# Rank products moved to the end of TensorE's step, smaller last routing groups, and three experts' weights loaded later on Sync

## The chip, the cores and the metric

One core of a Trainium2 chip. Its engines are named as in the profile: PE (TensorE; PEld is its weight load), DVE (VectorE), ACT (ScalarE), POOL (GpSimd) and SP (Sync, which only issues transfers). Each engine works through a queue of its own in program order and waits on semaphores. The metric is the device time of one launch in microseconds.

## The reference

A Mamba-2 layer (state-space duality form) with residual and layer norm, then a mixture of eight experts, of which each row uses one, again with residual and layer norm. Two sequences of 2048 rows, 256 wide, all in float32:

```python
x = L0_attn_u                                              # [2, 2048, 256]
x = _layernorm(x + _L0_attn_ref(x, ...), axis=-1)          # Mamba-2: 8 heads of 64, state 128
x = _layernorm(x + _L0_ffn_ref(x, ...), axis=-1)

def _L0_ffn_ref(hidden_states, Wr, W1, b1, W2, b2):
    ...
    router_logits = x @ Wr
    router_probs = jax.nn.softmax(router_logits, axis=-1)
    expert_idx = jnp.argmax(router_probs, axis=-1)
    p_max = jnp.max(router_probs, axis=-1, keepdims=True)
    def expert_mlp(w1, bb1, w2, bb2):
        h = jax.nn.gelu(x @ w1 + bb1, approximate=False)
        return h @ w2 + bb2
    ...
    out = p_max * next_states
```

## The kernel before

The 4096 rows are cut into 32 chunks of 128 (`NC`), which alternate between the two sequences. After a set-up phase, `mamba_steps` runs steps t = 0 to 38 (`NC + LAG`). Every engine has its own `step(t, par)`, written out in one block per engine, and the chunks are pipelined through the steps: in step t PE does the channel products of chunk t (`channels`, L590), the segment sums, the transposes of x, the transpose of B with the product CB and the z product of chunk t-1 (L688, L697, L702 and L703, L709), the output product of chunk t-4 (`out_product`, L649), the Y products of chunk t-2 (`y_products`, L662 and L665), the transposes of y of chunk t-3 (L726) and the state product of chunk t-2 (L736). From t = 32 on (no chunk t any more) the Y products stand ahead of the output product.

VectorE does in step t: the first half of the convolution's taps of chunk t (L1024), the masking of CB and the product with the decay of chunk t-1 (L1040, L1046), the second half of the taps, x times dt (L1054), then the Y steps of chunk t-2 and the residual of chunk t-4 interleaved (L1063 to L1092), then the state (L1097). GpSimd builds masks and scales, normalizes, and takes part in the routing. ScalarE does the activations and copies out of PSUM.

Routing goes by groups of chunks, `GROUPS`: seven groups of four, then one of three and one of one. Group g with last chunk lo+n-1 passes through these places, where `due(t, k)` names the groups with lo+n+k = t:

- in step lo+n+4, at the end of DVE's step: the picks (L1117 to L1135): logits times the reciprocal deviation from POOL's normalization (L492 to L497), the maximum, the one-hot choice and running counts `before`;
- in step lo+n+5, on PE behind `channels` (L677, L678): the rank product, whose result (`ranks`) says how many rows ahead of each row chose the same expert. It is written to bank 3, which the output product uses too (L646 makes the output product wait until DVE has read the ranks);
- in the same step on DVE: ranks times one-hot (L1035, behind the first taps), and at the end of the step four small operations that give the slot number and the probability (L1103 to L1109);
- from then on, on POOL at the end of steps that `sorted_in` gives: one indirect store for each chunk (L504), which puts row number and probability of its 128 rows into `slots` in HBM, a list sorted by expert. Chunk 24 is stored in step 34, chunks 25 to 27 in step 35, 28 to 30 in step 36, 31 in step 37.

When all stores have landed, SP loads the first eight blocks' entries (L432). On that POOL waits; it then gathers the rows of block after block (L534), and PE, ACT and DVE run 39 blocks of up to 128 rows, one expert each (`bstep`; L769 first product, L781 second). Blocks 0 to 7 belong to experts 0 to 7; for a later block the expert is looked up in a table that DVE computes at the start. DVE copies each block's first weights one block ahead (L1198).

The weights of the eight experts stay in SBUF, 2 MB each in two halves. Experts 0 to 4 and half of 5 are loaded early; the other half of 5, and 6 and 7, lie where the Mamba stage has its buffers, and ACT issues their five loads in steps 35 and 36 as these buffers come free (L852 to L863, by way of L360 and L362).

Of the kernel before, what the change touches and what calls it, by code (L numbers as in the profile page):

```python
# [15 lines left out]
P = 128  # L16
# [16 lines left out]
RING = 4  # L33
# [34 lines left out]
GROUPS = [(lo, 4) for lo in range(0, NC - 4, 4)] + [(NC - 4, 3), (NC - 1, 1)]  # L68
# [14 lines left out]
def sorted_in(t):  # L83

    steps = {lo + j: min(lo + n + 6 + j, max(lo + n + 5, NC + 3)) for lo, n in GROUPS for j in range(n)}
    return [c for c in range(NC) if steps[c] == t]
# [30 lines left out]
def on(c):  # L117

    return 0 <= c < NC
# [19 lines left out]
def build(nc, u, in_proj_w, conv_w, conv_b, dt_bias, a_log, d_param, norm_w, out_proj_w,  # L139
# [4 lines left out]
    with ctx:  # L144
# [240 lines left out]
        def _(sp):  # L385
# [45 lines left out]
            sp.wait_ge(s_slots, 16 * NC)  # L431
            sp.dma_start(entries[:, 0:STATIC, :], slots.rearrange("(e s) x -> s e x", e=NE)[0:P, :, :]).then_inc(g_static, 16)  # L432

# [121 lines left out]
        def _(pe):  # L555
# [83 lines left out]
            def out_product(t, par):  # L639
                c, p = t - 4, par  # L640
                if on(c):


                    wait(pe, q_yte, c + 1)
                    wait(pe, q_r, 4 * (c - 1) + 2)
                    for g in due(t, 5):  # L646
                        wait(pe, r_place, PLACE * g + 1)
                    for k in range(KI):
                        mm = pe.matmul(bank[3][:, 0:D + NE], yT[:, k, :], w_out[:, k, :], start=(k == 0), stop=(k == KI - 1))  # L649
                    mm.then_inc(q_op, 1)  # L650
# [17 lines left out]
            def step(t, par):  # L668
                if t > 0:
                    channels(t, par)  # L670
                for g in due(t, 5):
                    n = GROUPS[g][1]

                    wait(pe, q_r, 4 * min(t - 5, NC - 1) + 2)
                    wait(pe, r_pick, picks(g + 1))
                    ranks = bank[3][:, 0:n * NE]
                    pe.matmul(ranks, masks[:, M_LT, :], flat(onehot[:, 0:n, :]), start=True, stop=False)  # L677
                    pe.matmul(ranks, ones, flat(before[g % 2][:, 0:n, :]), start=False, stop=True).then_inc(r_rank, 1)  # L678
                c, p = t - 1, 1 - par
                if on(c):  # L680
# [20 lines left out]
                    wait(pe, q_cbm, c)  # L701
                    pe.transpose(bank[7][:, 0:P], xs[p][:, XD_TILES, :], ident)  # L702
# [26 lines left out]
                if on(c):  # L729

                    wait(pe, q_xdd, c + 1)
                    wait(pe, q_be, c + 1)
                    wait(pe, q_xdt, min(c + 2, NC))
                    wait(pe, q_xte, min(c + 2, NC))
                    wait(pe, q_s, c)
                    pe.matmul(bank[4][:, :], b_sb[p], xdd[p].rearrange("p h d -> p (h d)"),  # L736
                              start=True, stop=True).then_inc(q_st, 1)
            mamba_steps(step)
# [49 lines left out]
        def _(act):  # L788
# [51 lines left out]
            def step(t, par):  # L840
# [11 lines left out]
                if t == NC + 3:  # L852


                    act.wait_ge(s_ures[(NC - 1) % RING], 16 * NC // RING)
                    act.wait_ge(q_inz, NC)
                    expert_dma(act, s_late[5], 5, (1,))
                    act.wait_ge(q_yv, 4 * NC)
                    act.wait_ge(q_s, NC)
                    expert_dma(act, s_late[6], 6)  # L860
                if t == NC + 4:
                    act.wait_ge(q_sq, NC)
                    expert_dma(act, s_late[7], 7)  # L863
# [86 lines left out]
        def _(dve):  # L950
# [65 lines left out]
            def step(t, par):  # L1016
                def taps(c, p, n):
# [81 lines left out]
                for g in due(t, 5):  # L1099
                    lo, n = GROUPS[g]  # L1100

                    wait(dve, r_exp, g + 1)
                    dve.tensor_reduce(total[:, 0:n], ex[:, 0:n, :], AX, ALU.add).then_inc(r_place, 1)  # L1103
                    wait(dve, r_place, PLACE * g + 1)
                    dve.tensor_reduce(slot_f[:, 0:n], placed[:, 0:n, :], AX, ALU.add).then_inc(r_place, 1)
                    wait(dve, r_place, PLACE * g + 2)
                    dve.reciprocal(pairs[:, lo:lo + n, 1], total[:, 0:n]).then_inc(r_place, 1)
                    wait(dve, r_place, PLACE * g + 3)
                    dve.tensor_copy(slot_i[:, lo:lo + n], slot_f[:, 0:n]).then_inc(r_place, 1)  # L1109
                for g in due(t, 4):  # L1110
                    lo, n = GROUPS[g]
                    cs = slice(lo, lo + n)
                    over = lambda v: v.unsqueeze(2).broadcast_to([P, n, NE])

                    wait(dve, q_rstd, 3 * (lo + n))
                    wait(dve, r_place, PLACE * g)
                    dve.tensor_tensor(lt[:, 0:n, :], logits[:, cs, :], over(rstd[:, cs]), ALU.mult).then_inc(r_pick, 1)  # L1117
                    wait(dve, r_pick, picks(g) + 1)
                    dve.tensor_reduce(top[:, 0:n], lt[:, 0:n, :], AX, ALU.max).then_inc(r_pick, 1)
                    wait(dve, r_pick, picks(g) + 2)  # L1120
                    dve.tensor_tensor(lt[:, 0:n, :], lt[:, 0:n, :], over(top[:, 0:n]), ALU.subtract).then_inc(r_pick, 1)

                    wait(dve, r_pick, picks(g) + 3)
                    dve.scalar_tensor_tensor(out=first[:, 0:n, :], in0=lt[:, 0:n, :], scalar=0.0,
                                             in1=prio.unsqueeze(1).broadcast_to([P, n, NE]), op0=ALU.is_equal,
                                             op1=ALU.mult).then_inc(r_pick, 1)
                    wait(dve, r_pick, picks(g) + 4)
                    dve.tensor_reduce(low[:, 0:n], first[:, 0:n, :], AX, ALU.max).then_inc(r_pick, 1)
                    wait(dve, r_pick, picks(g) + 5)
                    wait(dve, r_rank, g)  # L1130
                    dve.tensor_tensor(onehot[:, 0:n, :], first[:, 0:n, :], over(low[:, 0:n]), ALU.is_equal).then_inc(r_pick, 1)
                    for j in range(n):
                        q, nxt = (g % 2, j + 1) if j + 1 < n else (1 - g % 2, 0)
                        wait(dve, r_pick, picks(g) + PICK + j)
                        dve.tensor_tensor(before[q][:, nxt, :], before[g % 2][:, j, :], onehot[:, j, :], ALU.add  # L1135
                                          ).then_inc(r_pick, 1)
# [123 lines left out]
```

## Time and profile before

| | us |
|---|---|
| median of 3 runs | 808.58 (807.02 to 809.51) |
| the profiled execution | 810.18 |
| its span | 808.4 |
| TensorE's mean granted clock, share of 2.4 GHz | 0.951 |
| busy: PE / PEld / DVE / ACT / POOL | 713.4 / 587.1 / 535.5 / 429.1 / 505.1 |
| chain that ended last, by engine | PE 60%, DVE 5%, issue 4%, POOL 3%, DMA 3% |

The page cuts the span into 40 slices of 20.2 us. PE is busy nine tenths in most of them; in the 23rd to 25th, from 444 to 505 us, it falls to 6, 3 and 0 tenths: this is the passage from the Mamba stage to the experts. All times in views are microseconds from the start of the span. In a timeline, a row gives start, duration (of xN instructions, merged), engine, line, operation and tiles, and in brackets the idle time before it and what ended it. "SPq" and "ACTq" are issues of transfers.

### The profile page before, as it was taken

How to read it: one execution, taken by the hardware profiler on the slowest of the kernel's cores; microseconds unless marked ns; L12 is line 12 of the kernel's file. 1: busy time of each engine (PE TensorE's matmuls, PEld its weight loads, DVE VectorE, ACT ScalarE, POOL GpSimd, SP SyncE). 2: the span in 40 equal slices, each digit the busy share in tenths (PEclk: the TensorE clock that was granted, in tenths of full speed). 3: DMA queues.
4: the chain of work that ended last, by engine and by line, in shares of the span. 5: the costliest groups of instructions: out<-in, count | busy, mean ns of one | idle time of the engine just before them, and what ended most of it. 6: DMA issues, size and time to landing. Idle time of an engine off the chain costs nothing.

```text
span 808.4 us, 15277 instructions
## 1 busy us (share of the span) xinstructions
PE 713.4 (88%) x5126; PEld 587.1 (73%) x5126; DVE 535.5 (66%) x1479; ACT 429.1 (53%) x998; POOL 505.1 (62%) x552
## 2 busy tenths in 40 slices
PE   6967999899898999989988630899999999999992
PEld 5854777577676776767766420899999999999992
DVE  1367999989998998999989561144544445444441
ACT  1238788678786886867867320333333333333330
POOL 1015678679787896977969460356666666666531
PEclk9989999999999999999999875799999999999997
DMA  8326200000101310012001075111111101111100
GB/s 284 121 93 229 96 21 21 28 14 27 25 16 28 119 27 22 20 28 67 27 21 22 27 208 72 40 40 33 35 39 41 35 27 41 39 40 34 31 6 0
DMA packets 33870, 43.28 MB, mean 54 GB/s; under 512 B 7709, under 2 KB 28961, under 8 KB 33666
## 3 DMA queue, kind: packets, MB, share of 16 engines
q10 hardware_dynamic: 10496, 16.78, 7.1%
q1 hardware_dynamic: 17538, 16.15, 6.9%
q0 software_dynamic: 5760, 9.38, 4.0%
q8 instruction: 43, 0.70, 0.4%
q14 instruction: 33, 0.27, 0.2%
HBM read 33.60 MB, written 9.60 MB: 53 GB/s over the span
## 4 chain that ended last, share of the span: by engine, by line
PE 60%; DVE 5%; issue 4%; POOL 3%; DMA 3%; POOLq 0%; ACTq 0%; ACT 0%; DVEq 0%
PE bank L769 18%; PE bank L781 17%; PE bank L649 4%; PE bank L590 4%; PE bank L709 4%; PE bank L662 3%; PE bank L665 3%; PE bank L688 2%; DMA slots<-arena 2%; PE bank L736 1%; PE bank L697 1%; PE bank L754 1%; POOL one_pass L472 1%; DVE arena L1135 1%; DVE arena L1097 1%
## 5 line engine op out<-in xcount | busy, mean ns | idle before, releaser
L1024 DVE SCALAR_TENSOR_TENSOR arena<-bank,arena 128x128 f32<-128x128 f32 x576 | 154.2, 343 | 7.3 <-ACT arena L818 7.0
L472 POOL TENSOR_TENSOR one_pass<-arena 128x1024 fp32r<-128x1024 f32 x64 | 119.9, 1892 | 51.7 <-ACT arena L834 51.7
L769 PE MATMUL bank<-arena 128*128 128x128 f32 x1248 | 148.1, 277 | 0.0
L769 PEld LDWEIGHTS bank<-arena 128*128 128x128 f32 x1248 | 145.0, 194 | 0.1
L781 PE MATMUL bank<-arena 128*128 (+1 forms) x624 | 141.0, 379 | 0.0
L943 ACT ACTIVATE arena<-bank,arena 128x128 f32<-128x128 f32 x312 | 89.1, 370 | 84.5 <-PE bank L769 84.5
L781 PEld LDWEIGHTS bank<-arena 128*128 128x128 f32 x624 | 115.7, 190 | 14.1
L590 PEld LDWEIGHTS bank<-arena 128*128 128x128 f32 x768 | 94.1, 195 | 21.8 <-issue 18.3
L590 PE MATMUL bank<-arena 128*128 128x131 f32 x768 | 95.0, 281 | 6.2 <-DVE arena L1024 6.2
L1209 DVE TENSOR_TENSOR arena<-bank,arena 128x256 f32<-128x256 f32 x39 | 16.6, 426 | 101.2 <-PE bank L781 101.2
L935 ACT COPY arena<-bank 128x256 f32<-128x256 f32 x39 | 14.6, 374 | 120.5 <-PE bank L754 120.5
L1198 DVE COPY arena<-arena 128x2048 f32 (+1 forms) x39 | 49.5, 1270 | 37.0 <-PE bank L769 27.0
L818 ACT ACTIVATE arena<-bank,arena 128x128 f32<-128x128 f32 x192 | 70.3, 457 | 4.4 <-PE bank L590 4.1
L462 POOL TENSOR_TENSOR arena<-arena 128x512 f32<-128x512 f32 x32 | 33.4, 1042 | 55.2 <-ACT arena L893 54.9
L649 PEld LDWEIGHTS bank<-arena 128*128 128x128 f32 x256 | 48.6, 190 | 24.9 <-issue 15.3
L649 PE MATMUL bank<-arena 128*128 128x264 f32 x256 | 62.7, 386 | 2.2 <-ACT arena L916 2.2
L709 PE MATMUL bank<-arena 128*128 128x512 f32 x128 | 63.8, 622 | 0.0
L534 POOL DMA_INDIRECT arena<-x_rows,arena x39 | 44.6, 1144 | 29.9 <-DMA arena<-slots 18.5
L547 POOL TENSOR_SCALAR arena<-arena 128x1 f32<-128x1 f32 x39 | 8.9, 229 | 85.3 <-DVE arena L1218 85.3
L525 POOL DMA_INDIRECT arena<-slots,arena x31 | 53.3, 1720 | 5.9 <-issue 5.9
L916 ACT COPY arena<-bank 128x512 f32<-128x512 f32 x32 | 18.7, 585 | 70.2 <-PE bank L726 70.2
L540 POOL DMA_INDIRECT out<-arena x39 | 42.0, 1077 | 17.9 <-issue 11.6
(161 smaller groups left out, 1296.8 us busy)
## 6 DMA issues: line engine op xcount, KB each, us to landing
arena<-in_L_ffn_W ACTq DMA_DIRECT2D x16, 1024.0 KB, 7.6
arena<-in_L_attn_u SPq DMA_DIRECT2D x16, 256.0 KB, 5.8
arena<-in_L_attn_u SPq DMA_DIRECT2D x32, 128.0 KB, 3.7
x_rows<-arena SPq DMA_DIRECT2D x32, 128.0 KB, 1.9
arena<-in_L_attn_in_proj_w SPq DMA_DIRECT2D x1, 1280.0 KB, 9.6
arena<-in_L_ffn_b SPq DMA_DIRECT2D x1, 1024.0 KB, 6.7
arena<-x_rows,arena POOLq DMA_INDIRECT x39, 2.8
out<-arena POOLq DMA_INDIRECT x39, 2.5
```

The lines of the kernel that those rows point to most:

```text
L472: pool.tensor_tensor(ub[part], heads(values_, c, P), masks[:, M_LE, :].unsqueeze(1) .broadcast_to([P, NH, P]), ALU.mult).then_inc(q_ub, 1)
L525: pool.indirect_dma_start(entries[:, c, :], None, slots, bass.IndirectOffsetOnAxis(ap=idx_i[:, c - STATIC:c - STATIC + 1], axis=0), bounds ...
L534: pool.indirect_dma_start(xg[c % ROWS], None, x1_rows[:, :], entry(c), bounds_check=limit_in, oob_is_err=False).then_inc(g_x[c % ROWS], 16)
L590: mm = pe.matmul(conv_in(m, 0, HALO + P), w_in[:, k, lo:lo + P], u_cols(c, k, 0, HALO + P), start=(k == 0), stop=(k == KD - 1))
L649: mm = pe.matmul(bank[3][:, 0:D + NE], yT[:, k, :], w_out[:, k, :], start=(k == 0), stop=(k == KI - 1))
L709: mm = pe.matmul(bank[2][:, :], u_cols(c, k, HALO, P), w_in[:, k, 0:DI], start=(k == 0), stop=(k == KD - 1))
L769: mm = pe.matmul(bank[(1, 6)[p] + m // 4][:, (m % 4) * P:(m % 4 + 1) * P], w1_cur[p][:, k, m * P:(m + 1) * P], xgT[p][:, k, :], start=(k = ...
L781: mm = pe.matmul(bank[3 + p][:, 0:D], hT[p][:, k, :], w2_sb[:, e, k, :] .rearrange("p o d -> p (o d)"), start=(k == 0), stop=(k == KF - 1))
L818: mm = act.activation(cv[p][:, m, :], conv_in(m, HALO, P), ACT.Identity, bias=cb_sb[:, m:m + 1], scale=cw_sb[:, m, HALO:TAPS])
L943: mm = act.activation(hT[p][:, m, :], bank[(1, 6)[p] + n][:, (m % 4) * P:(m % 4 + 1) * P], ACT.Gelu, bias=b1_cur[p][:, m:m + 1])
L1024: dve.scalar_tensor_tensor(out=cv[p][:, m, :], in0=conv_in(m, k, P), scalar=cw_sb[:, m, k:k + 1], in1=cv[p][:, m, :], op0=ALU.mult, op1=AL ...
L1198: dve.tensor_copy(w1_cur[p].rearrange("p k f -> p (k f)"), w1_sb[:, expert[c], :, :] .rearrange("p o k f -> p (o k f)")).then_inc(g_cur, 1)
```

## The change

Five things change.

- The groups: the last four chunks are groups of two, one and one instead of three and one.
- PE's rank product is written to bank 7, the bank of B and CB, instead of bank 3, and stands at the end of PE's step while t < 32 and at its start from t = 32 on. The transpose of B in the step behind it waits for DVE's reading of the ranks; the output product no longer does.
- DVE's place and pick operations stand together in `route()`: at the end of the step while t < 32, at its start from t = 32 on.
- `sorted_in`: groups whose last chunk is 27 or later are stored in the step of their rank product. Chunks 24 to 27 are stored in step 33, 28 and 29 in step 35, 30 in step 36, 31 in step 37.
- The five late loads leave ACT. SP issues them behind the load of the entries, when the fourth gather has landed.

```diff
-GROUPS = [(lo, 4) for lo in range(0, NC - 4, 4)] + [(NC - 4, 3), (NC - 1, 1)]
+GROUPS = [(lo, 4) for lo in range(0, NC - 4, 4)] + [(NC - 4, 2), (NC - 2, 1), (NC - 1, 1)]
...
-    steps = {lo + j: min(lo + n + 6 + j, max(lo + n + 5, NC + 3)) for lo, n in GROUPS for j in range(n)}
+    steps = {lo + j: lo + n + 5 + (j + 1 if lo + n < NC - 4 else 0) for lo, n in GROUPS for j in range(n)}
...
             sp.wait_ge(s_slots, 16 * NC)
+            mamba_done(sp)
             sp.dma_start(entries[:, 0:STATIC, :], slots.rearrange("(e s) x -> s e x", e=NE)[0:P, :, :]).then_inc(g_static, 16)
+            sp.wait_ge(g_x[AHEAD - 1], 16)
+            sp.wait_ge(q_y, NC)
+            sp.wait_ge(q_yv, 4 * NC)
+            expert_dma(sp, s_late[5], 5, (1,))
+            expert_dma(sp, s_late[6], 6)
+            expert_dma(sp, s_late[7], 7)
...
                     wait(pe, q_yte, c + 1)
                     wait(pe, q_r, 4 * (c - 1) + 2)
-                    for g in due(t, 5):
-                        wait(pe, r_place, PLACE * g + 1)
...
             def step(t, par):
+                def rank_products():
+                    for g in due(t, 5):
+                        n = GROUPS[g][1]
+
+                        wait(pe, r_pick, picks(g + 1))
+                        wait(pe, q_be, min(t, NC))
+                        wait(pe, q_cbm, min(t, NC))
+                        wait(pe, r_place, PLACE * (g - 1) + 1)
+                        ranks = bank[7][:, 0:n * NE]
+                        pe.matmul(ranks, masks[:, M_LT, :], flat(onehot[:, 0:n, :]), start=True, stop=False)
+                        pe.matmul(ranks, ones, flat(before[g % 2][:, 0:n, :]), start=False, stop=True).then_inc(r_rank, 1)
+
+                if t >= NC:
+                    rank_products()
                 if t > 0:
                     channels(t, par)
-                for g in due(t, 5):
-                    n = GROUPS[g][1]
-
-                    wait(pe, q_r, 4 * min(t - 5, NC - 1) + 2)
-                    wait(pe, r_pick, picks(g + 1))
-                    ranks = bank[3][:, 0:n * NE]
-                    pe.matmul(ranks, masks[:, M_LT, :], flat(onehot[:, 0:n, :]), start=True, stop=False)
-                    pe.matmul(ranks, ones, flat(before[g % 2][:, 0:n, :]), start=False, stop=True).then_inc(r_rank, 1)
...
                     wait(pe, q_be, c)
                     wait(pe, q_cbm, c)
+                    for g in due(t, 6):
+                        wait(pe, r_place, PLACE * g + 1)
                     pe.transpose(bank[7][:, 0:P], xs[p][:, XD_TILES, :], ident)
...
+                if t < NC:
+                    rank_products()
...
-                if t == NC + 3:
-
-
-                    act.wait_ge(s_ures[(NC - 1) % RING], 16 * NC // RING)
-                    act.wait_ge(q_inz, NC)
-                    expert_dma(act, s_late[5], 5, (1,))
-                    act.wait_ge(q_yv, 4 * NC)
-                    act.wait_ge(q_s, NC)
-                    expert_dma(act, s_late[6], 6)
-                if t == NC + 4:
-                    act.wait_ge(q_sq, NC)
-                    expert_dma(act, s_late[7], 7)
...
+                def route():
+                    for g in due(t, 5):
...
+                    for g in due(t, 4):
...
+                if t >= NC:
+                    route()
                 if on(t):
                     taps(t, par, 0)
-                for g in due(t, 5):
-                    n = GROUPS[g][1]
-
-                    wait(dve, r_rank, g + 1)
-                    ranks = bank[3][:, 0:n * NE].rearrange("p (c e) -> p c e", e=NE)
-                    dve.tensor_tensor(placed[:, 0:n, :], ranks, onehot[:, 0:n, :], ALU.mult).then_inc(r_place, 1)
...
+                if t < NC:
+                    route()
```

The operations inside `route()` are those of before, in the order ranks times one-hot, the four place operations, then the picks.

## Rows read from the trace of the kernel before

**Rows 1.** Windows: length, busy us (instructions) PE, PEld, DVE, ACT, POOL, clock, transfers' share, GB/s
```profile
199.35:214.06 14.71, 12.00 (x93) 9.02 (x92) 13.13 (x42) 9.59 (x21) 10.92 (x13) 1.00 0.08 19
366.66:400.92 34.26, 34.26 (x262) 25.50 (x261) 33.89 (x98) 28.66 (x58) 29.06 (x31) 1.00 0.20 55
400.92:417.44 16.52, 13.68 (x93) 9.98 (x91) 13.26 (x43) 9.82 (x21) 12.56 (x15) 0.90 0.09 17
```
**Rows 2.** Timeline, two steps with a rank product
```profile
204.90 0.38 PE L677 MATMUL bank<-arena 128*128 128x32 f32 x2 [2.71 <-DVE arena L1135]
...
404.32 0.18 DVE L1117 TENSOR_TENSOR arena<-arena 128x32 f32<-128x32 f32 x1
...
405.67 0.78 DVE L1135 TENSOR_TENSOR arena<-arena 128x8 f32<-128x8 f32 x4
...
406.37 2.41 DVE L1024 SCALAR_TENSOR_TENSOR arena<-bank,arena 128x128 f32<-128x128 f32 x9
...
406.60 0.38 PE L677 MATMUL bank<-arena 128*128 128x32 f32 x2 [2.84 <-DVE arena L1135]
```
**Rows 3.** Timeline, end of a step with place operations, and a step without routing
```profile
369.55 0.18 DVE L1103 TENSOR_REDUCE arena<-arena 128x4 f32<-128x32 f32 x1
...
369.94 2.41 DVE L1024 SCALAR_TENSOR_TENSOR arena<-bank,arena 128x128 f32<-128x128 f32 x9
...
384.23 1.29 DVE L1046 TENSOR_TENSOR arena<-bank,arena 128x512 f32<-128x512 f32 x2
...
386.11 1.15 PE L662 MATMUL bank<-arena 128*64 128x64 f32 x32
```
**Rows 4.** Timeline, steps 32 and 33
```profile
444.62 0.27 POOL L497 TENSOR_SCALAR arena<-arena 128x1 f32<-128x1 f32 x1
...
446.43 1.05 POOL L462 TENSOR_TENSOR arena<-arena 128x512 f32<-128x512 f32 x1
...
446.55 1.15 PE L662 MATMUL bank<-arena 128*64 128x64 f32 x32
...
455.32 2.47 DVE L1135 TENSOR_TENSOR arena<-arena 128x8 f32<-128x8 f32 x4
...
456.10 1.05 POOL L478 TENSOR_TENSOR arena<-arena 128x512 f32<-128x512 f32 x1
...
457.94 0.61 PE L677 MATMUL bank<-arena 128*128 128x32 f32 x2 [6.09 <-DVE arena L1135]
```
**Rows 5.** Timeline of the last stores, and last the landing times of line L504
```profile
469.16 1.08 POOL L504 DMA_INDIRECT slots<-arena  x1 [0.40 <-DVE arena L1072]
...
479.67 0.97 POOL L504 DMA_INDIRECT slots<-arena  x1 [0.30 <-issue]
...
480.17 0.15 DVE L1109 CAST arena<-arena 128x1 int32<-128x1 f32 x1
...
480.65 1.23 DVE L1198 COPY arena<-arena 128x2048 f32<-128x2048 f32 x1 [0.33 <-DVE arena L1109]
480.95 2.26 POOL L504 DMA_INDIRECT slots<-arena  x1 [0.30 <-issue]
...
DMA to landing us min/median/max: 3.5/5.1/14.6
```
**Rows 6.** The chain that ended last, in order of time: start, us, what
```profile
484.79 14.64 DMA slots<-arena
...
499.45 3.94 DMA arena<-slots
...
515.38 3.57 PE bank L769 x32
...
522.63 3.58 PE bank L769 x32
```
**Rows 7.** Windows (columns as rows 1) while late loads run; timeline of the last load's issue
```profile
475.00:480.00 5.00, 1.59 (x8) 1.45 (x8) 2.63 (x19) 2.41 (x5) 3.62 (x5) 0.65 1.07 324
...
473.53 1.61 ACTq L362 DMA_DIRECT2D arena<-in_L_ffn_W  x1
```

More of the change, by code:

```diff
@@ L1016, in step @@
             def step(t, par):
+                def route():
+                    for g in due(t, 5):
+                        lo, n = GROUPS[g]
+                        wait(dve, r_rank, g + 1)
+                        ranks = bank[7][:, 0:n * NE].rearrange("p (c e) -> p c e", e=NE)
+                        dve.tensor_tensor(placed[:, 0:n, :], ranks, onehot[:, 0:n, :], ALU.mult).then_inc(r_place, 1)
+                        wait(dve, r_exp, g + 1)
+                        dve.tensor_reduce(total[:, 0:n], ex[:, 0:n, :], AX, ALU.add).then_inc(r_place, 1)
+                        wait(dve, r_place, PLACE * g + 1)
+                        dve.tensor_reduce(slot_f[:, 0:n], placed[:, 0:n, :], AX, ALU.add).then_inc(r_place, 1)
+                        wait(dve, r_place, PLACE * g + 2)
+                        dve.reciprocal(pairs[:, lo:lo + n, 1], total[:, 0:n]).then_inc(r_place, 1)
+                        wait(dve, r_place, PLACE * g + 3)
+                        dve.tensor_copy(slot_i[:, lo:lo + n], slot_f[:, 0:n]).then_inc(r_place, 1)
+                    for g in due(t, 4):
+                        lo, n = GROUPS[g]
+                        cs = slice(lo, lo + n)
+                        over = lambda v: v.unsqueeze(2).broadcast_to([P, n, NE])
+                        wait(dve, q_rstd, 3 * (lo + n))
+                        wait(dve, r_place, PLACE * g)
+                        dve.tensor_tensor(lt[:, 0:n, :], logits[:, cs, :], over(rstd[:, cs]), ALU.mult).then_inc(r_pick, 1)
+                        wait(dve, r_pick, picks(g) + 1)
+                        dve.tensor_reduce(top[:, 0:n], lt[:, 0:n, :], AX, ALU.max).then_inc(r_pick, 1)
+                        wait(dve, r_pick, picks(g) + 2)
+                        dve.tensor_tensor(lt[:, 0:n, :], lt[:, 0:n, :], over(top[:, 0:n]), ALU.subtract).then_inc(r_pick, 1)
+                        wait(dve, r_pick, picks(g) + 3)
+                        dve.scalar_tensor_tensor(out=first[:, 0:n, :], in0=lt[:, 0:n, :], scalar=0.0,
+                                                 in1=prio.unsqueeze(1).broadcast_to([P, n, NE]), op0=ALU.is_equal,
+                                                 op1=ALU.mult).then_inc(r_pick, 1)
+                        wait(dve, r_pick, picks(g) + 4)
+                        dve.tensor_reduce(low[:, 0:n], first[:, 0:n, :], AX, ALU.max).then_inc(r_pick, 1)
+                        wait(dve, r_pick, picks(g) + 5)
+                        wait(dve, r_rank, g)
+                        dve.tensor_tensor(onehot[:, 0:n, :], first[:, 0:n, :], over(low[:, 0:n]), ALU.is_equal).then_inc(r_pick, 1)
+                        for j in range(n):
+                            q, nxt = (g % 2, j + 1) if j + 1 < n else (1 - g % 2, 0)
+                            wait(dve, r_pick, picks(g) + PICK + j)
+                            dve.tensor_tensor(before[q][:, nxt, :], before[g % 2][:, j, :], onehot[:, j, :], ALU.add
+                                              ).then_inc(r_pick, 1)
@@ L1098, in step @@
                                       ALU.add).then_inc(q_s, 1)
[L1099 to L1136, printed above, removed]
```

## The prediction

> **What bounds the kernel now.** I read the cores first (one core, mean granted clock 0.951), then the chain of work that ended last, then the windows of single steps, then the timeline of one step with a rank product, one without, and the end of the Mamba stage.
> The chain has three stretches. Up to about 440 us it runs through PE and VectorE. From there until the load of the entries at 499.45 hardly any matrix work is on it, and its largest piece is one store of slots that takes 14.64 us to land [rows 6]. Then PE does one block of 128 rows every 522.63 - 515.38 = 7.25 us, without a gap, to the end [rows 6]. So PE bounds the experts, and nothing in this change touches a block's arithmetic. What can move is the step loop and the stretch between the stages.
>
> In the loop, three steps without a rank product take 34.26 us, 11.42 each, with PE busy 34.26 and VectorE 33.89 of them: both are full. The step with a rank product takes 16.52 us at a clock of 0.90, 5.1 more; six steps have one (t = 9, 13, ... 29). Five of them take 16.5 (the last stands in the rows), and the one at 199.35, at full clock, takes 14.71, 3.3 more [rows 1]. The timeline says why. VectorE picks experts at the end of step t from 404.32 to the end of its last add at 406.45; PE has long done its channel products of step t+1 and stands 2.84 us in front of the rank product [rows 2]. Behind it in PE's queue are the segment sums, transposes and all that feeds VectorE, so VectorE goes idle later in the same step: 13.26 busy of 16.52 [rows 1]. After an idle time of 2.71 us (at 204.90) the granted clock stayed at 2.4 GHz; after 2.84 us (at 406.60) it fell to 1.2 GHz for part of the step [rows 1, 2]. The two levels differ by 16.52 - 14.71 = 1.81 us a step.
>
> **Part 1, the rank product behind PE's step.** Nothing of its work goes away: PE still spends the two pairs, under 0.8 us at 0.38 a pair [rows 2]. But it is asked for a whole step after the picks, so the wait of 2.84 us ends. What is late next? VectorE's picks still stand ahead of its taps, 406.37 - 404.32 = 2.05 us [rows 2], and its five place operations now all stand at the end of the following step: 0.39 us for four (369.55 to 369.94) and about 0.1 for the product with the ranks [rows 2, 3]. In an ordinary step the masked decay (the pair from 384.23 to 385.52) is ready 0.59 us before PE starts on it at 386.11 [rows 3]. So PE will stand at the Y products for about 2.05 - 0.5 = 1.5 us. That is below the 2.71 us which left the clock alone, so I take the full clock. VectorE then never waits, and the excess of a rank step is its own work: 2.05 + 0.5 = 2.55, less the 0.1 that it now idles in some ordinary steps: 2.45. Five steps save 5.1 - 2.45 = 2.65 each, the sixth 3.3 - 2.45 = 0.85: 14.1 us. The new wait ahead of the transpose of B (until VectorE has read the ranks out of that bank) has the channel products, the segment sums and the transposes of x in front of it; I cost it at nothing, and if its cover is gone it holds up the Y products by perhaps 0.3 us a group, 2 us in all. Bounds for the part: 17 (the excess is only the 2.05 of the picks) and 8 (1 us a group lost to the new waits); with the clock lost in every rank step it is 4.
>
> **Part 2, the last steps.** From t = 32 on VectorE routes first. At t = 32 it waits until the normalization of chunk 27 ends at 444.89, picks for 2.05 us, and only then masks and multiplies the decay of the last chunk, which before released the Y products at 446.55 [rows 4]. The picks also meet GpSimd's product at 446.43. In step 32 of before, four adds that take 0.78 us together elsewhere took 2.47, and ended only after GpSimd's product of 456.10 [rows 2, 4]. I charge one such product, 1.05 us, so this step gets 2.05 + 1.05 = 3.1 us longer. In exchange PE no longer stands 6.09 us before 457.94, waiting for these picks [rows 4]; and the Y products and the output product behind it ran at 1.2 GHz, worth about 1.8 by part 1. I give back half of that, since PE idles about 3 us in step 32 now. Net 6.1 + 0.9 - 3.1 = 3.9 us earlier.
> Then GpSimd takes it away. All of chunks 24 to 27 are stored in step 33, behind chunk 23: four stores more ahead of step 34, each 480.95 - 479.67 = 1.28 us of GpSimd [rows 5], 5.1 us, and the normalizations of chunks 30 and 31, on which the last picks wait, stand behind them in its queue. The groups of one and one let the last picks start no later than before. I put the last slot number, before at 480.32, at 0.5 us earlier (bounds 1.5 earlier, 3.5 later: low clock, and GpSimd winning the port twice more).
> What gets better is the queue: before, the last ones were back to back and the last began at 484.79, 4.5 us behind the slot number [rows 5, 6]. Now three wait for chunk 31's normalization, and the last begins about 1 us after its slot number, at 480.9. It meets VectorE's copies of the first experts, as the store at 480.95 did (2.26 instead of 0.97) [rows 5]: 1.3 us. Together GpSimd is done with the last store 484.79 + 0.97 - (480.9 + 2.26) = 2.6 us earlier.
>
> **Part 3, the late loads.** Five loads of 1024 KB, 5.2 MB, were issued on ScalarE, the last from 473.53 to 475.14, and 324 GB/s moved from 475 to 480 [rows 7]; the stores shared the engines with them, and the last took 14.64 us where the median is 5.1 and the least 3.5 [rows 5, 6]. Moved behind the fourth gather they can't meet a store. I take 4.3, the middle of the two, beside the 1.3 for the copies. Landing: 480.9 + 1.3 + 4.3 = 486.5; before, the load of the entries went out at 499.45 [rows 6]. So it, and with it every block, starts 12.9 us earlier. Bounds 8.5 (placement 3.5 later, 5.1 and more to land) and 16. The load of the entries itself, 3.94 us, and the gathers behind it stay [rows 6].
> On Sync nothing stands behind the loads but the wait for the end. They now run beside blocks 0 to 3. 5.2 MB need 16 us at 324 GB/s and 30 us at the mean rate of before (469 to 499, if it ended with the last store). Expert 5's second half is needed six blocks on, expert 6's weights some 4.8 blocks of 7.25, 35 us, after the first: cover of 3 us even if the loads took 30 from 2 us on. The fifth and sixth gathers are in flight when they begin and have 20 us. I cost it at nothing; the first gather of a pair of slots (needed 7 us after its issue) may take 14.6 us as the store did, if loads are still in flight 23 us into the stage: 0 to 4 us.
> The Trainium skill speaks against this part. "Trainium Kernel Development and Optimization", Key Constraints, says that transfers issued from Sync, ScalarE and GpSimd run on the same 16 engines and interleave; so the loads do not become cheaper, they only change what they meet. By that sentence alone the gain would be paid back by the gathers; I judge by the cover just given that it is not.
>
> **Sum.** Against the profiled execution (810.18 us, span 808.4): 14.1 + 12.9 + 0 = 27.0, so 783.2. The median of the runs shown is 808.58, 0.2% below; in proportion 781.6 us. A measurement here can tell about 0.3%, 2.4 us, from no change.
>
> **Rivals.**
> A, the clock stays lost in the loop (0.14). The idle time of PE moves from the rank product to the Y products. If it is nearer to 2.8 than to 1.5 us, because the picks delay the taps and these the next channel products too, five steps keep their low clock and the loop gives 4 us. For: VectorE is full. Against: 0.59 us of slack, and only 2.05 us of delay. 4 + 12.9: 793.3, in proportion 791.7.
> B, the stores are slow by themselves (0.13). Nine stores were issued from 469 on and the last landed at 499.4, 3.3 us each [rows 5, 6]; a lone one has a median of 5.1. If each costs the engines 3 us whatever else they do, taking the loads away brings only the 2.6 us of the queue. Against: the least is 3.5 from start to landing, and the loads moved all that time. 14.1 + 2.6: 793.5, in proportion 791.9.
> C, the port (0.08). In step 32 the picks run beside three products of GpSimd in a row, the first at 446.43. If VectorE loses each turn, it is not 1.05 but about 3.1 us [rows 4]: 785.2, in proportion 783.7. Beside it stands the Trainium skill, "SBUF — State Buffer", section "SBUF: two separate sides": the pair that VectorE and GpSimd share is an exclusive lock, held for a whole instruction. By that rule 3.1 is the more likely; by the adds of step 32, which went on after one product, 1.05.
> D, slower than before (0.02). The place is expert 6's weights, which VectorE copies about 35 us after the first block; the three loads to there are 3.1 MB and start 2 us in. Each microsecond by which they land after 35 us is a microsecond of PE's. It needs 27.0 us of that to lose, so a rate below 3.1 MB / 60 us = 52 GB/s, where rows 7 show 324. If they came at 40 GB/s, block 6 would wait 45 us and the time be 826.
> E, no change (0.01): the picks were on the chain, but another engine sets the pace, and the tail gives back what the loop gains.
> The forecast has 0.62. The range takes in A and B: 775.5 to 793; the far bounds (8 + 8.5 - 4 and 17 + 16) would be 796 and 775.6. Faster by over 0.3%: 0.97; within: 0.01; slower: 0.02.
>
> **What would show it.** Loop: steps with a rank product at 13.8 to 14.0 us, PE's idle time at the Y products (not at the rank product) 1.3 to 1.8 us, and a clock of 1.00 in them; VectorE without idle time. A is right if the clock is 0.9 there. End: five stores in a row on GpSimd behind chunk 29, with chunk 30's normalization behind them; the adds of step 32 stretched by 1 us (C: 3 us). The last store lands 4 to 6 us after its start; if it is over 10 with no load in flight, B is right. Experts: loads landing within 20 to 30 us, blocks at 7.25 us throughout; a gap before block 5, 6 or 8 is the cost that I left out. The prediction is wrong if a rank step stays over 15.5 us or if the last slot number comes over 3 us later than in this sum.

## The result, and the profile after

Four runs of the changed kernel have a median of 787.2 us (786.73 to 789.58), against 807.9 us (807.02 to 809.51) for the kernel before: the ratio is 0.9747, 95% interval 0.9721 to 0.9774. It is 20.7 us faster; the forecast was 27.0 us, and 781.6 us. The range held the time, in its upper half.

Below, times are split at four points: the first full step's channel products on TensorE (PE), the channel products of t = 31, the issue of the load of the entries on Sync, and PE's first product of an expert block. The columns of before and after are one execution each. That of before took 810.18 us, 2.3 above its median, and that of after 786.73, 0.5 below its own, so the stages add up to more than the 20.7 us between the medians.

| us | before | after | change | forecast |
|---|---|---|---|---|
| start to the first full step | 91.28 | 91.70 | +0.4 | 0 |
| loop, to the channel products of t = 31 | 337.52 | 323.03 | -14.5 | -14.1 |
| from there to the load of the entries | 70.65 | 61.80 | -8.9 | -12.9 |
| load of the entries to the first block | 9.55 | 9.55 | 0 | 0 |
| first block to the end | 299.40 | 298.82 | -0.6 | 0 |
| span | 808.4 | 784.9 | -23.5 | -27.0 |

The loop came out as forecast, and the tail, from the last channel products to the entries, gave 4 us less.

**The loop.** Windows of the kernel after; columns as in [rows 1]. The first and third are steps with a rank product, the second is three steps without:
```profile
148.78:162.62 13.84, 11.97 (x92) 8.84 (x91) 13.44 (x42) 10.59 (x22) 11.53 (x14) 1.00 0.07 20
...
355.24:389.57 34.33, 34.33 (x263) 25.60 (x263) 33.55 (x99) 28.02 (x57) 28.89 (x31) 1.00 0.19 54
389.57:403.32 13.75, 12.00 (x93) 8.90 (x91) 13.35 (x42) 10.63 (x22) 12.46 (x15) 1.00 0.11 21
```
Where the kernel before has 16.52 us at a clock of 0.90 [rows 1], this one has 13.75 at 1.00. All six such steps take 13.73 to 14.04 us at a clock of 1.00, the steps between them 11.4 as before. Timeline of the last of them, kernel after:
```profile
394.20 0.78 DVE L1061 TENSOR_TENSOR arena<-arena 128x8 f32<-128x8 f32 x4
...
397.60 1.29 DVE L1089 TENSOR_TENSOR arena<-bank,arena 128x512 f32<-128x512 f32 x2
...
398.94 1.15 PE L667 MATMUL bank<-arena 128*64 128x64 f32 x32 [1.31 <-DVE arena L1089]
...
402.95 0.30 PE L683 MATMUL bank<-arena 128*128 128x32 f32 x2
```
PE's wait of 2.84 us ahead of the rank product [rows 2] is gone (L683 has no idle time in brackets); it now waits 1.31 us at the Y products (L667) for the masked decay. In the other rank steps this wait is 1.31 to 1.45 us, and the clock held through it.

**Step 32.** Timeline of the kernel after, VectorE (DVE), GpSimd (POOL) and PE, with the Y products at the end:
```profile
432.23 3.83 DVE L1061 TENSOR_TENSOR arena<-arena 128x8 f32<-128x8 f32 x4
432.39 1.05 POOL L469 TENSOR_TENSOR arena<-arena 128x512 f32<-128x512 f32 x1
433.39 1.04 POOL L472 TENSOR_TENSOR arena<-arena 128x512 f32<-128x512 f32 x1
434.39 1.03 POOL L485 TENSOR_TENSOR arena<-arena 128x512 f32<-128x512 f32 x1
...
437.70 1.97 PE L667 MATMUL bank<-arena 128*64 128x64 f32 x32 [5.24 <-DVE arena L1089]
439.61 2.08 PE L670 MATMUL bank<-arena 128*128 128x512 f32 x2
```
The four adds that end the picks take 3.83 us here and 0.78 in the loop: from 432.39 to 435.42 GpSimd runs three products with no gap between them, and VectorE's pending adds did not get in between. PE stands 5.24 us in front of its Y products and then runs them at the lower level of 1.2 GHz: 1.97 and 2.08 us, where the kernel before has 1.15 for the first of these [rows 4]. The low level did not come on top of that of before; it moved. Windows from the Y products to the transposes of y, in steps 32 and 33, columns as in [rows 1], first two of the kernel before:
```profile
446.55:450.38 3.83, 3.83 (x42) 2.96 (x43) 1.23 (x2) 2.11 (x4) 3.66 (x5) 1.00 0.19 55
458.90:464.57 5.67, 5.67 (x43) 4.21 (x43) 0.89 (x2) 0.00 (x0) 0.00 (x0) 0.65 0.02 4
```
and the same two of the kernel after:
```profile
437.70:443.65 5.95, 5.95 (x42) 4.39 (x43) 1.24 (x2) 1.45 (x4) 0.76 (x2) 0.62 0.00 0
445.40:449.24 3.84, 3.84 (x44) 2.97 (x43) 3.07 (x11) 2.31 (x6) 2.45 (x4) 1.00 0.01 2
```
In before PE idles 6.09 us ahead of the rank product of step 33 [rows 4], and the granted clock is low there; in after it idles in step 32, and the clock is low there.

From the channel products of t = 31 to the Y products of step 32 it is 22.97 us; before it was 446.55 - 428.80 = 17.75 ([rows 4]; the channel products of t = 31 start at 428.80 in the timeline of before and at 414.73 in that of after). The step got 5.2 us longer up to there, not 3.1.

**The last stores.** GpSimd's timeline of the kernel after:
```profile
453.83 1.08 POOL L511 DMA_INDIRECT slots<-arena  x1 [0.43 <-issue]
...
459.03 0.97 POOL L511 DMA_INDIRECT slots<-arena  x1 [0.30 <-issue]
...
465.89 0.27 POOL L504 TENSOR_SCALAR arena<-arena 128x1 f32<-128x1 f32 x1
466.58 1.09 POOL L511 DMA_INDIRECT slots<-arena  x1 [0.42 <-issue]
467.98 0.98 POOL L511 DMA_INDIRECT slots<-arena  x1 [0.30 <-issue]
469.26 1.68 POOL L511 DMA_INDIRECT slots<-arena  x1 [0.30 <-issue]
471.25 1.62 POOL L511 DMA_INDIRECT slots<-arena  x1 [0.30 <-issue]
...
481.35 1.05 POOL L541 DMA_INDIRECT arena<-x_rows,arena  x1 [8.49 <-DMA arena<-slots]
```
VectorE's timeline, the last slot number and the copies of the first experts' weights behind it:
```profile
469.10 0.15 DVE L1035 CAST arena<-arena 128x1 int32<-128x1 f32 x1
469.59 1.23 DVE L1205 COPY arena<-arena 128x2048 f32<-128x2048 f32 x1 [0.33 <-DVE arena L1035]
...
470.80 1.22 DVE L1205 COPY arena<-arena 128x2048 f32<-128x2048 f32 x1
```
And the chain of the kernel after, which answers to [rows 6]:
```profile
471.25 5.27 DMA slots<-arena
476.53 3.93 DMA arena<-slots
```
Five stores in a row begin at 453.83, with the normalization of chunk 30 (to 462.22) behind them, as forecast. The last slot number is there at 469.25, the last store begins 2.0 us later and lands in 5.27 us where it took 14.64 [rows 6].

**The experts.** Windows of the kernel after while the late loads run:
```profile
490.00:495.00 5.00, 5.00 (x46) 5.00 (x46) 1.35 (x2) 3.44 (x13) 0.00 (x0) 1.00 1.02 349
...
505.00:510.00 5.00, 5.00 (x41) 4.82 (x40) 2.64 (x6) 1.52 (x5) 1.76 (x3) 1.00 0.09 33
```
The loads are issued from 488.12 on and the rate falls before 510: they are over in some 17 to 22 us, and PE is busy all of that time. From the second block on they start every 7.25 us, as before.

### The profile page after: what moved, and what is told of

Its sections match the earlier page's. It is cut to its first block and busy times, and to the rows that moved or that the text cites. A ratio compares the mean times of both kernels' runs of the same rounds, so it can differ in the third digit from the quotient of the medians.

```text
span 784.9 us, 15312 instructions
## 1 busy us (share of the span) xinstructions
PE 707.4 (90%) x5130; PEld 583.3 (74%) x5130; DVE 534.9 (68%) x1490; ACT 430.3 (55%) x999; POOL 505.4 (64%) x552
## 5 line engine op out<-in xcount | busy, mean ns | idle before, releaser
L797 PEld LDWEIGHTS bank<-arena 128*128 128x128 f32 x624 | 115.6, 190 | 14.1
L939 ACT COPY arena<-bank 128x256 f32<-128x256 f32 x39 | 14.6, 375 | 108.4 <-PE bank L770 108.4
L654 PE MATMUL bank<-arena 128*128 128x264 f32 x256 | 64.6, 395 | 0.0
L532 POOL DMA_INDIRECT arena<-slots,arena x31 | 57.4, 1851 | 5.9 <-issue 5.9
L722 PE MATMUL bank<-arena 128*128 128x512 f32 x128 | 60.2, 592 | 0.0
L541 POOL DMA_INDIRECT arena<-x_rows,arena x39 | 41.7, 1069 | 19.9 <-issue 11.4
L667 PEld LDWEIGHTS bank<-arena 128*64 128x64 f32 x1024 | 33.2, 140 | 28.3 <-DVE arena L1089 20.7
```

Source lines behind the costliest of these rows:

```text
L532: pool.indirect_dma_start(entries[:, c, :], None, slots, bass.IndirectOffsetOnAxis(ap=idx_i[:, c - STATIC:c - STATIC + 1], axis=0), bounds ...
L722: mm = pe.matmul(bank[2][:, :], u_cols(c, k, HALO, P), w_in[:, k, 0:DI], start=(k == 0), stop=(k == KD - 1))
L797: mm = pe.matmul(bank[3 + p][:, 0:D], hT[p][:, k, :], w2_sb[:, e, k, :] .rearrange("p o d -> p (o d)"), start=(k == 0), stop=(k == KF - 1))
```

## The experiments

Each kernel's stages were measured as in the table above, in one trace each. The kernels ran on different chips, so each ratio is to the kernel before on the same chip, whose median was 806.16 us for 1 to 4, 807.45 for 5 to 8 and 805.98 for 9 to 12. "Tail" is from the channel products of t = 31 to the issue of the load of the entries: before 70.65, after 61.80. The loop took 322.95 to 323.11 us in every kernel that has the rank product at the end of PE's step. Traces scatter elsewhere: 5 and 9 are the same kernel, with tails 0.6 us apart, and the first full step starts at 90.85 to 93.73 us, though no edit touches what stands ahead of it.

| | median us | ratio to before (95%) | tail | last store to land |
|---|---|---|---|---|
| 1 rank products alone | 794.96 | 0.9851 (0.9814 to 0.9888) | 68.90 | 12.62 |
| 2 late loads on Sync alone | 803.79 | 0.9971 (0.9953 to 0.9988) | 64.47 | 8.48 |
| 3 after, loads back on ScalarE | 791.54 | 0.9831 (0.9796 to 0.9867) | 66.75 | 10.17 |
| 4 after, groups of three and one | 786.63 | 0.9766 (0.9734 to 0.9799) | 63.03 | 5.76 |
| 5 after, picks of step 32 later | 780.57 | 0.9669 (0.9632 to 0.9706) | 55.88 | 5.37 |
| 6 after, stores spread | 786.96 | 0.9741 (0.9706 to 0.9776) | 61.40 | 6.43 |
| 7 after, products behind picks | 783.22 | 0.9690 (0.9647 to 0.9732) | 58.56 | 5.51 |
| 8 after, loads a little earlier | 792.10 | 0.9807 (0.9769 to 0.9845) | 61.90 | 5.16 |
| 9 kernel 5 again | 780.40 | 0.9678 (0.9661 to 0.9695) | 55.29 | 4.80 |
| 10 kernel 5, two stores later | 779.57 | 0.9679 (0.9660 to 0.9698) | 54.20 | 6.11 |
| 11 kernel 5, copies held | 780.78 | 0.9687 (0.9670 to 0.9704) | 54.73 | 4.66 |
| 12 10 and 11 together | 779.47 | 0.9674 (0.9655 to 0.9693) | 53.93 | 6.56 |

**1. The rank products alone**, put into the kernel before; late loads, groups and last steps as they were.

> The kernel before with the first part alone: rank products in the bank of B and CB at the end of TensorE's step and place operations at the end of VectorE's while t < 32; groups, order of the last steps, stores and late loads as before. Theory (the parts add up; in the trace of the changed kernel the sixteen hundred ns of clock and the idle time of six rank steps are gone): 14 to 15 us less than before, about 793.5 us, rank steps of 13.8 us. Rival (the two kernels' loops are not comparable, part of the 14 us came from the later parts): under 10 us less, over 798.

It took 794.96 us, 11.2 less than before on this chip (9.0 to 15.0 by the interval). The loop took 322.97 us, as in after: the whole gain of part 1 is this edit's, and the routing at the end has no share in it. Whether the other bank matters by itself was not tried. The tail came out 1.75 us shorter than before's; with the same row of stores and the same loads in flight the last store landed in 12.62 instead of 14.64 us. By so much can this landing differ between two traces.

**2. The late loads alone**, moved in the kernel before from ScalarE's steps 35 and 36 to Sync:
```diff
-                if t == NC + 3:
-                    ...
-                    expert_dma(act, s_late[5], 5, (1,))
+            sp.wait_ge(g_x[AHEAD - 1], 16)
+            ...
+            expert_dma(sp, s_late[5], 5, (1,))
```

> The kernel before with the late loads alone moved to Sync behind the fourth gather. Theory: the last store lands about 5 us after its start instead of 14.6, everything behind it starts 9 us earlier, blocks stay at 7.25 us: about 799 us. Rival (stores are slow by themselves, or the loads cost the experts what they cost the stores): at most 3 us less, 805 or more.

803.79 us, 2.4 less than before on this chip (1.0 to 3.8 by the interval): the rival's "at most 3 us less", and far from 9. The chain of this kernel has:
```profile
487.96 8.48 DMA slots<-arena
496.46 3.92 DMA arena<-slots
```
No load is in flight there, and the last store still takes 8.48 us. So of 14.64 us the loads had 6.2, or 4.1 if kernel 1's 12.62 is taken, and the store's landing stays 3 us above after's 5.27. The loads did not cost the blocks what they had cost the store: from the first block to the end it is 299.07 us. The tail is 6.2 us shorter than before's, but this trace lost 3.2 us ahead of the tail, where the edit changes nothing (the first rank step took 17.86 us instead of 16.50). Why the runs gained less than the tail is open. What differs from after is, above all, the row of stores: nine of them begin from 472.34 on, the last six with nothing but 0.30 us of issue between them.

**3. The loads back on ScalarE** in the kernel after, the opposite edit.

> The changed kernel with the late loads put back on ScalarE in steps 35 and 36. Theory: they start at about 455 us, the stores from 456 on share the engines with them and the last one lands 12 to 15 us after its start instead of 5.3: 7 to 9 us more than the changed kernel, about 795. Rival (since the stores now begin earlier and the queue is shorter, most have landed before they meet a load): at most 3 us more, 790.

791.54 us, between the two: the tail is 4.95 us longer than after's. The chain of this kernel:
```profile
470.54 10.17 DMA slots<-arena
```
Its windows while that store lands, columns as in [rows 1]:
```profile
470.00:475.00 5.00, 0.00 (x0) 0.00 (x0) 4.40 (x21) 0.00 (x0) 1.85 (x2) 0.50 1.22 299
475.00:480.00 5.00, 0.00 (x0) 0.00 (x0) 2.52 (x9) 0.00 (x0) 0.00 (x0) 0.50 0.64 114
```
The transfers' share is 1.22 and 0.64 there, and the landing is 4.9 us longer than without them. In both orders of the stores the loads thus cost 4 to 6 us of landing, not all 9.4.

**4. Groups of three and one** in the kernel after:
```diff
-GROUPS = [...] + [(NC - 4, 2), (NC - 2, 1), (NC - 1, 1)]
+GROUPS = [...] + [(NC - 4, 3), (NC - 1, 1)]
```

> The changed kernel with the last groups of three and one again instead of two, one and one. Theory: GpSimd is busy with the five stores and two normalizations until 466 us anyway, so chunks 28 to 31 are stored back to back from there in both: no difference over 1 us, 786 to 788. Rival (the smaller groups are what brings the last slot number forward): 2 to 4 us slower, 789 to 791.

786.63 us, as the theory had it: no difference that the runs can tell. The tail of the one trace is 1.2 us longer. The split into two, one and one is worth nothing that can be measured here.

**5. The picks of step 32 behind the masked decay**, in the kernel after. They then stand where they stood before the change, on VectorE's queue, behind what PE waits for:
```diff
-                if t >= NC:
+                if t > NC:
                     route()
...
                     dve.tensor_tensor(xdt[p], bank[4][:, :]..., heads(dt_all, c), ALU.mult).then_inc(q_xdt, 1)
+                if t == NC:
+                    route()
```

> The changed kernel, with VectorE's picks of step 32 moved from the step's start to behind the masked decay and x times dt, where VectorE waits for TensorE anyway. Theory (the lock and the order together cost 5.1 us on VectorE, 5.2 us of idle time and the low clock on TensorE): TensorE's idle time before the Y products of step 32 falls from 5.24 us to under 1, they run at 2.4 GHz, and all behind is 6 us earlier: about 781. Rival (GpSimd's five stores set the end, not this): under 2 us, 785 or more.

780.57 us, the gain that the theory named. Timeline of this kernel, last the first operation of its picks:
```profile
431.16 1.29 DVE L1089 TENSOR_TENSOR arena<-bank,arena 128x512 f32<-128x512 f32 x2
...
432.51 1.15 PE L667 MATMUL bank<-arena 128*64 128x64 f32 x32
...
432.97 2.53 DVE L1043 TENSOR_TENSOR arena<-arena 128x32 f32<-128x32 f32 x1
```
The Y products begin 17.78 us behind the channel products of t = 31 (17.75 in before), at full clock and without idle time. The tail is 5.9 us shorter. The picks still collide with GpSimd's products: their first operation, 0.20 us in after, takes 2.53 here, and the chain runs through it. But it now runs beside PE's Y and output products instead of ahead of them. VectorE's first Y step of chunk 30 (L1108; L1106 in after) starts 22.65 us behind the channel products instead of 26.99.

**6. Four stores spread over three steps** (24 in step 33, 25 and 26 in 34, 27 in 35), in the kernel after:
```diff
+    steps.update({NC - 7: NC + 2, NC - 6: NC + 2, NC - 5: NC + 3})
```

> The changed kernel, with the stores of chunks 24 to 27 spread: 24 in step 33, 25 and 26 in step 34, 27 in step 35, so that the normalizations of chunks 30 and 31 do not stand behind five stores. Theory: normalization of chunk 30 ends 3.8 us earlier (three stores of 1.28 us), the last slot number too; four instead of three stores wait in front of the last, so the last store starts 2.5 to 3.5 us earlier: about 784. Rival (the stores only move to the end of the queue, which is as long): no change within 1 us, 787.

The rival was right: 786.96 us. The normalization of chunk 30 ended 3.66 us earlier, counted from the channel products of t = 31 (43.84 instead of 47.50 us), but the last row now has five stores and not four, the last of them begins only 1.6 us earlier on that count and takes 6.43 us to land. The tail gained 0.4, less than the two traces of kernel 5 differ by.

**7. GpSimd's products of step 32 behind the picks**, in the kernel after, so that the two don't meet:
```diff
+                    if t == NC:
+                        wait(pool, r_pick, picks(group_of(NC - 5) + 1))
```

> The changed kernel, with GpSimd's three products of step 32 made to wait for VectorE's picks of that step, and nothing else. Theory (the four adds took 3.83 instead of 0.78 us because GpSimd's products hold the shared port one after the other): the adds take 0.8 us, VectorE's masked decay comes 3 us earlier, the time is 2 to 4 us less, about 784. Rival (the adds are slow for another reason, or the products are needed as early): adds still over 2 us, or no gain or a loss, 787 or more.

783.22 us, as the theory had it; the tail is 3.24 us shorter. Timeline of this kernel:
```profile
433.84 1.04 POOL L471 TENSOR_TENSOR arena<-arena 128x512 f32<-128x512 f32 x1 [0.84 <-DVE arena L1063]
...
435.29 1.15 PE L669 MATMUL bank<-arena 128*64 128x64 f32 x32 [2.19 <-DVE arena L1091]
```
The adds take 0.78 us again, and PE starts its Y products 19.92 instead of 22.97 us behind the channel products: the 3.05 us are those of the adds. Delaying GpSimd cost nothing that shows.

**8. The late loads right behind the entries' load**, without waiting for the fourth gather, in the kernel after:
```diff
-            sp.wait_ge(g_x[AHEAD - 1], 16)
```

> The changed kernel, with the late loads right behind the load of the entries on Sync, without the wait for the fourth gather. Theory (loads and small transfers share the engines packet by packet): the load of the entries and the first two gathers take 2 to 6 us longer together, the first block starts as much later, 790 to 793. Rival (the first gathers are short enough to pass): within 1 us, 787.

792.10 us, within what the theory named. The chain of this kernel:
```profile
477.25 5.68 DMA arena<-slots
485.18 6.45 DMA arena<-x_rows,arena
```
From the entries' load to the first block it takes 14.90 us instead of 9.55, with an unchanged tail. The wait on Sync, which held the loads back from 476.53 to 488.12 in after, is worth 5.35 us.

**9 to 12.** Kernel 5 once more, as the partner on the same chip; with the stores of chunks 26 and 27 in step 34; with VectorE's first weight copies held until the slots have landed; and with both.

> The kernel with the picks of step 32 behind the masked decay once more, as the partner of the next three on the same chip. Both theories: 780.5 us as before it, within 0.3%.

> Beside the moved picks, the stores of chunks 26 and 27 go from step 33 to step 34, so that three stand in a row ahead of the normalization of chunk 30 and not five, and two ahead of that of chunk 31. Theory (the end of the tail is set by the last slot number, and the row of stores costs it 2 x 1.28 us at chunk 30): the last number and with it the last store come 2.5 us earlier, 778 us. Rival (the two stores only change places and the row at the end, bounded by the rate at which POOL makes stores, stays as late, as it did where four stores were spread without moving the picks): 780.5 us, less than 0.8 us gained in the trace from the last channel products to the load of the entries.

> Beside the moved picks, VectorE's two copies of 128x2048 for the first experts wait until all slots have landed, so that nothing of VectorE runs beside the last four stores. Theory (the stores of 1.68 and 1.62 us in place of 0.98 are stretched by the copies at the port): all four stores take 1.0 us, the last lands 1.3 us earlier, entries load 1.3 us earlier, 779.3 us. Rival (the fourth store in a row is long by itself, or the landing takes the 1.3 us back since the stores go out closer together): the stores stay at 1.6 us, or they shorten and the entries load no earlier; 780.5 us.

> The two edits together, on top of the moved picks. Theory (they are independent, one moves the number, the other the stores behind it): 3.8 us below the kernel with the picks alone, 776.7 us. Rival (each is limited by the stores' own backlog at the end): no more than the better of the two alone, 779 us or above.

```diff
+    steps.update({NC - 6: NC + 2, NC - 5: NC + 2})
...
+            dve.wait_ge(s_slots, 16 * NC)
             block_steps(bstep, -1, BLOCKS + 1)
```
The times are 780.40, 779.57, 780.78 and 779.47 us: none can be told from another. 10 lies between its two forecasts, 11 and 12 are on their rivals' side. Stage by stage, each edit did something at its place and then lost most of it. In 10 the last store began 48.07 instead of 50.47 us behind the channel products, 2.4 us earlier, and landed in 6.11 instead of 4.80 us. In 11 the four stores took 1.09, 0.98, 0.97 and 0.97 us, where 9 has 1.67 and 1.62 for the last two. So the copies stretch the stores, but the tail gained only 0.6 us. This trace is no clean comparison: PE's z product of step 32 took 3.29 us there instead of 1.88, at a granted clock of 0.56, and the Y products began 1.6 us later than in 9. Between 10 and 12, which differ by the same edit, the last store begins 0.7 us earlier (47.36 instead of 48.07), lands 0.45 later, and the tail gains 0.3. GpSimd's timeline of kernel 12, the first and the last of six stores:
```profile
453.95 1.08 POOL L512 DMA_INDIRECT slots<-arena  x1 [0.43 <-issue]
...
462.01 0.97 POOL L512 DMA_INDIRECT slots<-arena  x1 [0.30 <-issue]
```
The chain of kernel 12:
```profile
462.01 6.56 DMA slots<-arena
```
Its windows ahead of the landing:
```profile
464.00:466.00 2.00, 0.00 (x0) 0.00 (x0) 0.00 (x0) 0.00 (x0) 0.00 (x0) 0.50 0.00 0
466.00:468.00 2.00, 0.00 (x0) 0.00 (x0) 0.00 (x0) 0.00 (x0) 0.00 (x0) 0.50 0.00 0
```
Six stores begin from 453.95 on and the last lands at 468.57: 14.6 us, or 2.4 a store with the last one's way to memory counted in. From 464 to 468 no engine has an instruction (VectorE is held in this kernel), and the transfers' share is 0.00: the core waits for stores that move next to nothing. Without loads in flight the landing of the last store is 4.66 to 5.76 us where the row that ends in it has four (after and kernels 4, 5, 7, 8, 9, 11), 6.43 for five (6), 6.11 and 6.56 for six with a short gap (10, 12), 8.48 for nine with two gaps (2). A longer row goes with a longer landing, but no fixed price per store comes out. In 11 the four stores, 1.28 to 1.40 us apart, land in 5.01, 4.68, 4.79 and 4.66 us: no growth within the row. In after's five from 453.83 on it is 3.14, 4.75, 5.81, 6.46 and 6.97. What sets the landing was not isolated.

## Why the prediction was right, and where it was wrong

**Part 1, right.** Rank steps at 13.73 to 14.04 us (13.8 to 14.0 forecast), the idle time of PE moved to the Y products at 1.31 to 1.45 (1.5 forecast), full clock, 14.5 us against 14.1. Experiment 1 shows that it is this edit's alone. The new wait ahead of the transpose of B cost nothing that shows, as costed. Rival A is out: the clock survived an idle time of 1.45 us in this place, as it had survived 2.71 [rows 2].

**Part 2, wrong.** The step that failed is the 0.5 us by which the last slot number was to come earlier. Counted from the channel products of t = 31 it came at 54.52 us (469.25 - 414.73) against 51.52 before (480.32 - 428.80): 3.0 us later, 3.5 off. Its term "one such product, 1.05 us" was mis-sized: the adds took 3.83 - 0.78 = 3.05 us longer, that of three products, and experiment 7 gave 3.24 us back when they no longer met. That is 2.0 of the 3.5. Rival C had this price. The prediction took one product from the adds of before's step 32, but even these had lost 2.47 - 0.78 = 1.69 us there, not 1.05 [rows 2, 4]. The Trainium skill, "SBUF — State Buffer", section "SBUF: two separate sides", calls the pair shared by VectorE and GpSimd an exclusive lock for a whole instruction; the trace agrees, with 3.05 us for three products of 1.03 to 1.05. Here a waiting add lost three turns running.

Another 1.2 us is the clock. The prediction gave back 0.9, half of 1.8, since "PE idles about 3 us in step 32 now"; PE idled 5.24. From the Y products to the transposes of y, step 32 took 5.95 us instead of 3.83 and step 33 3.84 instead of 5.67: 0.3 us lost where 0.9 was to be gained. The last 0.3 of the 3.5 is not taken apart.

The placement was the costlier half of the mistake: experiment 5 leaves the collision but puts the picks behind the masked decay, and gains 5.9 us. The five stores in a row were as forecast, but 5.1 us of them ahead of chunk 30's normalization mattered little. Experiments 6 and 10 remove part and gain 0.4 and 1.1 us of tail.

The last store began 2.0 us behind the number and not 1.1: the copies stretched two stores, where 1.3 us was charged for one.

**Part 3, right in its sum, wrong in half of its reason.** The landing was put at 5.6 us and was 5.27. But the reason given was the loads, for the whole of 14.64 - 5.27 = 9.4 us. Experiments 2 and 3 give them 6.2 and 4.9 us (4.1 in place of 6.2 by kernel 1's landing). The remaining 3 to 4.5 go with the shorter row of stores, an effect of part 2's order, as far as the landings of kernels 6, 10, 12 and 2 show it; it was not isolated. That the two together came to the forecast 5.6 us is in part luck. Rival B, the stores slow by themselves, thus has a third to a half of it, though its time of 791.9 us was not reached. The loads were hidden beside the blocks, as costed. The Trainium skill, "Trainium Kernel Development and Optimization", Key Constraints, has transfers from all issuers on the same 16 engines, interleaved; experiment 8 shows it, with 5.35 us from the entries to the first block if the loads are issued some 11 us earlier. The change escapes this cost because Sync waits for the fourth gather.

**In the sum** the loop gave 0.4 us more, the last slot number 3.5 less, the last store's start 0.9 less, its landing 0.3 more; with the small differences at both ends, 23.5 us of span in place of 27.0. D and E are out: no block waited for a weight.

The best version is 12 or 10 by its median, 779.5 us; but only the step from after to 5 can be told by the runs, and kernel 5 needs no more than moving one call.

## What to carry to other kernels

Before work is moved ahead of an operation that another engine waits for, write down which products of GpSimd can run beside it. An unbroken run of three cost VectorE all of their time here, not that of one, so put such work behind the operation that releases the other engine. Where the last of several small indirect stores takes long to land, take it apart into bulk transfers in flight and the row of stores ahead of it, by removing one at a time: either alone may explain only half. Two steps that shorten the same tail are worth testing together, since what the first brings forward may be held up further on.

## What was not expected of the hardware

- Four adds of VectorE, 0.78 us by themselves, took 3.83 us beside three products of GpSimd of 1.03 to 1.05 us: the waiting engine got no turn between back-to-back instructions of the other. In kernel 5 a single operation of 0.20 us took 2.53 the same way.
- A store of slots by GpSimd took 1.62 to 1.68 us to issue, instead of 0.97, beside VectorE's copies of 128x2048, and 0.97 again once these were held.
- The transfers' share is 0.00 in the last 4 us before the last of six small indirect stores has landed, and no engine runs. With no load in flight such a store landed 4.66 to 5.76 us after its start at the end of a row of four, and 8.48 at the end of nine.
